# Moving half of the layers' rotary sums from GpSimd to VectorE in a kernel of four interleaved streams

## The chip, the cores and the metric

The kernel runs on one core of a Trainium2 chip. The metric is the device time of one execution in microseconds, as the median of the runs shown. The profile is of one execution.

## What is computed

The reference takes x of 16 sequences of 256 tokens with 128 features, all in float32, and adds two branches to it. The first is a normed attention block with 8 heads that share one k and one v. The second takes its input as 2 layers of local attention (8 heads of 64, windows of 64 tokens that look back one window) and a gated feed-forward part, each with a residual. The part that the change touches is this one of each layer:

```python
qkv = h @ wqkv
q, k, v = jnp.split(qkv, 3, axis=-1)
q = l2norm(q) * qs
k = l2norm(k) * ksc
q = q * cos * scale + rotate_half(q) * sin * scale
k = k * cos / scale + rotate_half(k) * sin / scale
o = local_attention(q, k, v)
```

The kernel turns first and norms afterwards: the norm's factor is one number per token and head, and so may come last.

## The kernel before, in words

The 16 sequences go through the core as four streams (s = 0 to 3), in four rounds (k = 0 to 3). A stream does one sequence in a round: the attention block, then for l = 0 and 1 a layer's attention and its feed-forward part, then a last norm. A sequence has two tiles of 128 tokens (t = 0 and 1). Each stream has its own buffers and two banks of PSUM, `BK[:, 0]` and `BK[:, 1]`; weights are shared.

Each engine's program is cut into steps (a `yield` ends one), and `TURNS` holds for every engine a string of digits: the stream whose next step is issued next (`run_streams`, L1192). Inside a stream the order of steps is fixed by the code; between streams it is fixed by this string. Engines start their instructions in the order issued, so a step that waits for a semaphore holds back all that stand behind it on its engine.

A layer's attention on one tile goes like this. TensorE projects q, k and v (`project`, L962) from the turned activations `xT`. ScalarE squares q and k from PSUM into `tc` (L485). VectorE forms the two rotary products of each, x times cosines into `ta` (L713) and the half-swapped x times sines into `tb` (L716). GpSimd adds them, q and k in one step each (L381). VectorE sums the squares by head (L721, twice: `squared_norms`) and takes a floor for them (L728, `sm`). GpSimd raises this to the power -0.5 (L385), and VectorE multiplies the sums of products by it (L735, `normed_qk`). TensorE transposes them (L858), ScalarE copies them out (L497), TensorE forms the scores (L995), VectorE their negated maximum (L742), ScalarE the exponentials (L508), VectorE the inverse of their sums (L747), GpSimd the product of the two (L392), TensorE turns them (L1038) and multiplies by v.

Some waits matter here. `tc` is one buffer per stream: the squares of tile 1's q (L485) wait until the sums of tile 0's squares are done, that is, for `sm` of tile 0 (L484). v is copied (L491) over the first tile's products in `tb`, so tile 0's copy waits for tile 0's sum of q and tile 1's copy for tile 0's sum of k (L490). SyncE moves part of v by DMA (L319) after the sum of tile 1's q. The bank of v must be copied out before the transposes of tile 0 use it (L970).

At the start of the program VectorE first waits for four loads (`scale_first_projections`, L555: the identity, a gain and two weights) and scales two weights, and then does stream 0's first statistics (`opening_stats`) and norm (`opening_normed`); GpSimd first fills 27 small constants, and all other engines wait for them. TensorE's first transposes wait for the same four loads and for the normed x, and the first projection for the scaled weights as well. The copy of the turned x out of PSUM for the layers is L476, in two halves of 64 partitions.

ScalarE needs a table for the exponential and another for the GELU (L541). A load of a table is put before the first instruction that needs the other one; copies and squares work with both.

Of the kernel before, what the change touches and what calls it, by code (L numbers as in the profile page):

```python
# [14 lines left out]
TOK = 256  # L15
TILES = TOK // P
# [54 lines left out]
def sandwich_kernel(nc: bass.Bass, x, norm_g, Wq, Wkv, Wout, out_norm_g, wqkv, q_scale, k_scale, wo,  # L71
# [4 lines left out]
    with ExitStack() as ctx:  # L76
# [143 lines left out]
        qk_rot = Signal("rotary_sum_ready", 2 * TILES * DEPTH)  # L220
# [44 lines left out]
        def _(sp):  # L265
# [39 lines left out]
            def parts(s, k):  # L305
                b = k * STREAMS + s

                def attention_block():
                    if k + 1 < ROUNDS:
                        yield  # L310
                        sp.wait_ge(x1_ready[s], x1_ready.at(k, 0))
                        sp.dma_start(xin[s][:, :, :], x_v[b + STREAMS]).then_inc(s_ld[s], 16)

                def layer_attention(l):
                    yield
                    sp.wait_ge(kv_sb[s], kv_sb.at(k, 1 + l * TILES + 1))
# [12 lines left out]
                return attention_block, layer_attention, layer_ffn, last_norm  # L329
# [6 lines left out]
        def _(pool):  # L336
# [12 lines left out]
            def parts(s, k):  # L349
# [61 lines left out]
        def _(act):  # L411
# [3 lines left out]
            def parts(s, k):  # L415
# [49 lines left out]
                def layer_attention(l):  # L465
# [85 lines left out]
        def _(dve):  # L551
# [37 lines left out]
            def parts(s, k):  # L589
# [39 lines left out]
                def attention_block():  # L629

                    if k == 0 and s == 0:
                        yield
                        scale_first_projections()
                    if k == 0:
                        yield
                        opening_stats(0)
                        yield
                        opening_normed(0)

# [64 lines left out]
                def layer_attention(l):  # L704
# [13 lines left out]

                    def squared_norms(t, part):
# [32 lines left out]
                    for t in range(TILES):  # L752
# [365 lines left out]
def nothing():  # L1118
# [6 lines left out]
        "121002331020331002113223103220123100123301230121302302132013"  # L1125
    ),
    "gpsimd": (
        "0123001122330000000110101012112100212221233231103333322122030300332003111111202022001212113333303121"
        "2022330330021231132232330000000110010120120112222212131311032323232333130303200010111320210200112221"
        "1130302231321203030313232311323220303300101010110010122100221222110132322333232313033033200100311011"  # L1130
        "1002022112112332302232321303133032201011332223030300000110110110102120121231123202233331332223203030"
        "320001111131002020222211232310133323210333321323"
    ),
    "scalar": (
        "0001021121020023001313001230101112302010102201011223130210133020330032020030220001012120013013103310"
        "0311200212100311202110111131322132213102132122302330320331332222022102022313203333130303332132200110"
        "2333110020012210011001211100020301001201111322332111133122212332233022222331323021322100321330303303"
        "0333103101000001201011311003232230212023210330132212222211320110032101303232002320302100003123010001"
        "3133000103022120130221013211121122111111221322113032120322322232030332233323023313303303311313020321"
        "2112030101000120021312100330021001210013020012013112113211312112212033023203223223220122020100121333"  # L1140
        "3033103333033103033201302212110121021211200310210320323013221112332120312003332233203303012010012101"
        "2031000110130030003201311120213002213011112211221112210223033222323220322303232233132301331013033333"
        "0031331031220102102010003311030210021001001132010012201111321232132132312122223133222202320223231330"
        "2330113333033100333201232110100200001110021221003101023300132131231321123210122002002303333220002132"
        "3100100221031013000001103313311113231212011002110211111221333223322023230212303022223322332022132013"
        "0133330330331301021223001201000100211032210003002203030122122011322221133221111131221310212330203310"
        "323332223312113333331333232223333"
    ),
    "vector": (
        "0001213200301012112233320301100000102000020010000131001000012112103121110211201103212223112123113203"  # L1150
        "1221032003330223332332212300103132233330221000033023132101020030322311101032121101100012202120103121"
        "1120222321130113332030233332223230112213321230330113010330100330020010212231132131131030323223222323"
        "2223032301330130000200120100001011000200031211301020112112101222222213122321111311321023100222233330"
        "2321323333002333013331333202001310210120020111100231310021113100002222031010022232231111312100113202"
        "0323322332133000233211221000130100130103333011233223123121231211233322002222232131033030333030213301"
        "2300101001000011131002111110002031200201201111122222323211202011230232322223332320312333332001133033"
        "3311033102303010202010131103201110023211100002030120311011132223211220221213333232032222333220032121"
        "1133003333013012330210321201020010120112121133332002232223232013013303330303131000020012001001010100"
        "1102012311010101322112111013322122131212030223202333312312233312223302200330223333101030323012030100"
        "2100112122010113000023113010202210232233222213121212102223131313021302333330202303131333100133301232"  # L1160
        "121120332231132233223333"
    ),
    "tensor": (
        "0021012102003013101320103202101012101020100332130120103020320311002002111200312022311313001121232002"
        "3201331010220131302332121103013101233123032010110320230202202322132130011313302323323011020313312221"
        "2122001101202320110300201233031013320213131131312323012300221122312013230000230031233113021301033032"
        "0101203112010330123223223323203010321022023121210332001012013211002300201231301201302231301100021223"
        "0221013223233112120011013113302123023112032032331232000023323102023131030133121122131102013301302022"
        "1212132100330120230200230331013210030123121113013110023232013230232120002100211112102331032130303233"
        "0312323230112212210203210101323220130120333300312120312003120113323230303101001201211211032201031032"  # L1170
        "0220310022130132002301132212110113033221233003221332322301002011233013001121330213303131332031202102"
        "0123122310302101220032031013302013200211323212331013132223112031202231202101332320002031303311123031"
        "2211030023012012301223010220103301033012233103012331210213010202011003323232001011232102103101223010"
        "3103132031231210332201100110122131332213231030310223302310002021222302301232003213113301031321202102"
        "0123322310021012321331002200302233022323030113122021313113021030123303110012202331211322313233131123"
# [53 lines left out]
```

## Time and profile before

| what | value |
|---|---|
| median of 3 runs | 1014.93 us (1014.56 to 1015.24) |
| the profiled execution, its own time | 1015.93 us |
| its span, first to last instruction | 1014.1 us |
| granted TensorE clock, mean | 0.995 |
| TensorE matmuls busy | 943.4 us (93%) |
| VectorE busy | 772.4 us (76%) |
| ScalarE busy | 766.8 us (76%) |
| GpSimd busy | 617.2 us (61%) |

The span is shorter than the execution's time by 1.8 us, which lie around it. The busy time of an engine is the union of its instructions' spans; those of TensorE's matmuls overlap their neighbours, so that 93% busy is not 93% of its peak.

### The profile page before, as it was taken

The page shows a single profiled execution, that of the slowest core. Times are in us where ns is not written, and L with a number is a line of the kernel's source. Part 1 is how long each engine was busy: PE and PEld are TensorE (multiplying, and loading weights), DVE is VectorE, ACT ScalarE, POOL GpSimd, SP SyncE. Part 2 cuts the span into 40 slices and gives each one's busy share as a digit, 9 for nine tenths or more (in the row PEclk, how much of TensorE's full clock was granted, in tenths as well). Part 3 has the DMA queues.
Part 4 walks back from the last instruction along what each step waited for, and adds up shares of the span by engine and source line. Part 5 has one row for each costly group of instructions (what it writes and reads, how often), then busy time and mean ns, then how long its engine had stood idle before and what let it go on. Part 6 is the DMA issues. An engine that isn't in the chain of part 4 may idle for free.

```text
span 1014.1 us, 24677 instructions
## 1 busy us (share of the span) xinstructions
PE 943.4 (93%) x9496; PEld 662.7 (65%) x9496; DVE 772.4 (76%) x2268; ACT 766.8 (76%) x2163; POOL 617.2 (61%) x479
## 2 busy tenths in 40 slices
PE   5999899999999999989899989999899999899996
PEld 3655677567766566757676557666676657576675
DVE  5387877987676887978764878796885788869876
ACT  4657687888666689799776578989886677698993
POOL 5237766885334676776631577587843465948861
PEclk9999999999999999999999999999999999999999
DMA  6001000000000000000000010000000001000000
GB/s 197 2 2 38 17 12 2 22 12 8 11 17 22 12 23 12 1 23 2 22 17 2 1 42 18 12 12 12 23 12 7 1 2 27 22 2 12 22 12 21
DMA packets 16374, 18.63 MB, mean 18 GB/s; under 512 B 4437, under 2 KB 11393, under 8 KB 16257
## 3 DMA queue, kind: packets, MB, share of 16 engines
q1 hardware_dynamic: 16257, 17.06, 6.4%
q8 instruction: 75, 1.23, 0.5%
q14 instruction: 42, 0.34, 0.1%
HBM read 6.56 MB, written 2.10 MB: 9 GB/s over the span
## 4 chain that ended last, share of the span: by engine, by line
PE 57%; ACT 26%; DVE 13%; issue 2%; POOL 0%; DMA 0%; SPq 0%; POOLq 0%; ACTq 0%; DVEq 0%
ACT ta L508 10%; PE ps L962 9%; PE ps L891 7%; PE ps L879 6%; PE ps L858 6%; PE ps L940 5%; PE ps L1094 5%; PE ps L1038 3%; PE ps L995 3%; PE ps L1107 3%; ACT ta L452 2%; DVE ta L713 2%; PE ps L1054 2%; DVE tb L716 2%; PE ps L1064 2%
## 5 line engine op out<-in xcount | busy, mean ns | idle before, releaser
L381 POOL TENSOR_TENSOR ta<-ta,tb 128x512 f32<-128x512 f32 x128 | 165.1, 1299 | 99.2 <-DVE tb L716 99.0
L962 PE MATMUL ps<-wqkv_s,xT 128*128 128x512 f32 x384 | 199.1, 615 | 9.5 <-DVE tb L716 5.5
L508 ACT ACTIVATE ta<-ps,nmax 128x128 f32<-128x128 f32 x512 | 182.8, 387 | 22.7 <-DVE nmax L742 21.8
L385 POOL TENSOR_TENSOR rn<-sm,halfpow 128x16 f32<-128x16 f32 x64 | 189.4, 2961 | 8.3 <-DVE sm L728 7.4
L392 POOL TENSOR_TENSOR ta<-ta,rsm 128x512 f32<-128x512 f32 x128 | 140.0, 1102 | 59.9 <-DVE rsm L747 59.7
L353 POOL TENSOR_TENSOR rstd<-arg,halfpow 128x2 f32<-128x2 f32 x80 | 58.0, 725 | 180.4 <-DVE arg L609 119.5
L508 ACT ACTIVATION_READ_ACCUMULATOR ta<-ps,nmax 128x1 f32 x512 | 115.9, 226 | 0.0
L742 DVE TENSOR_REDUCE nmax<-ps 128x4 f32<-128x512 f32 x128 | 84.6, 683 | 30.8 <-PE ps L995 30.2
L713 DVE TENSOR_TENSOR ta<-ps,tab 128x512 f32<-128x512 f32 x128 | 87.2, 682 | 25.5 <-ACT tc L485 25.0
L858 PE MATMUL ps<-ident,ta 128*128 128x128 f32 x672 | 98.9, 278 | 6.0 <-DVE ta L735 5.1
L858 PEld LDWEIGHTS ps<-ident,ta 128*128 128x128 f32 x672 | 76.7, 142 | 38.1 <-issue 16.6
L1094 PE MATMUL ps<-xT,w_s 128*128 128x256 f32 (+1 forms) x384 | 98.2, 386 | 1.7 <-ACT xT L535 1.4
L485 ACT ACTIVATE tc<-ps 128x512 f32<-128x512 f32 x128 | 76.7, 610 | 23.3 <-PE ps L962 16.0
L735 DVE TENSOR_TENSOR ta<-ta,rn 128x512 f32<-128x512 f32 x128 | 93.5, 757 | 0.0
L452 ACT ACTIVATE ta<-ps 128x512 f32<-128x512 f32 x128 | 71.6, 601 | 28.9 <-PE ps L940 28.5
L962 PEld LDWEIGHTS ps<-wqkv_s,xT 128*128 128x128 f32 x384 | 61.6, 191 | 43.6 <-issue 18.8
L716 DVE TENSOR_TENSOR tb<-ps,tab 128x512 f32<-128x512 f32 x128 | 87.0, 680 | 0.0
L1038 PE MATMUL ps<-ident,ta 128*128 128x128 f32 x512 | 78.3, 280 | 9.1 <-ACT ta L508 7.6
L721 DVE TENSOR_REDUCE ss<-tc 128x8 f32<-128x512 f32 x128 | 83.0, 672 | 0.0
L368 POOL TENSOR_TENSOR rn<-sm,halfpow 128x9 f32<-128x9 f32 x32 | 57.6, 1806 | 38.1 <-DVE sm L646 37.9
L523 ACT ACTIVATE tc<-ps 128x512 f32<-128x512 f32 x128 | 75.4, 619 | 7.0 <-PE ps L1038 6.8
L1038 PEld LDWEIGHTS ps<-ident,ta 128*128 128x128 f32 x512 | 56.9, 141 | 34.0 <-ACT ta L508 20.4
(118 smaller groups left out, 1977.4 us busy)
## 6 DMA issues: line engine op xcount, KB each, us to landing
tb<-tb SPq DMA_DIRECT2D x64, 128.0 KB, 2.3
xin<-in_L_attn_x_dram SPq DMA_DIRECT2D x16, 128.0 KB, 2.2
out_dram<-x SPq DMA_DIRECT2D x16, 128.0 KB, 1.8
wqkv_s<-in_L_ffn_wqkv_dram SPq DMA_DIRECT2D x2, 768.0 KB, 7.6
w_raw<-in_L_ffn_w_dram SPq DMA_DIRECT2D x1, 682.0 KB
wo_s<-in_L_ffn_wo_dram SPq DMA_DIRECT2D x1, 512.0 KB, 10.0
wq_s<-in_L_attn_Wq_dram SPq DMA_DIRECT2D x1, 256.0 KB, 3.1
wout_s<-in_L_attn_Wout_dram SPq DMA_DIRECT2D x4, 64.0 KB
```

The costliest lines, as they stand in the source:

```text
L381: pool.tensor_tensor(t1[s][:, t, this], t1[s][:, t, this], t2[s][:, t, this], ALU.add).then_inc(qk_rot[s], 1)
L385: pool.tensor_tensor(rn[s][:, t, :], sm[s][:, t, :], halfpow[:, 0:2 * HEADS], ALU.pow).then_inc(rn_ready[s], 1)
L392: pool.tensor_tensor(probs, probs, rsm[s][:, t, e, :].unsqueeze(2).broadcast_to([P, PAIRS, P]), ALU.mult).then_inc(pn_ready[s], 1)
L452: act.activation(pa[s][:, c % 2, e, :, :].rearrange("p b n -> p (b n)"), BK[:, e, :], ACT.Exp, scale=SIM_SCALE).then_inc(p_sb[s], 1)
L508: ins = act.activation(pb[s][:, t, e, c, :], BK[:, e, cols(c)], ACT.Exp, bias=nmax[s][:, t, e, c:c + 1], accum_out=psm[s][:, t, e, c:c + 1])
L713: dve.tensor_tensor(t1[s][:, t, this].rearrange("p (h d) -> p h d", d=DH), heads, cs, ALU.mult)
L716: dve.tensor_tensor(t2[s][:, t, this].rearrange("p (h b d) -> p h b d", b=2, d=DH // 2), turned, sn, ALU.mult).then_inc(qk_t[s], 1)
L735: dve.tensor_tensor(by_head(qk[s][:, t, this]), by_head(t1[s][:, t, this]), rn[s][:, t, part * HEADS:(part + 1) * HEADS].unsqueeze(2).broa ...
L858: ins = pe.transpose(dst[:, cols(c)], src[:, cols(c)], ident[:, :])
L962: return pe.matmul(BK[:, bank, :], shifted(t), wqkv_s[l][:, part * INNER:(part + 1) * INNER], start=True, stop=True)
L1038: ins = pe.transpose(BK[:, bank, cols(c)], pb[s][:, t, e, c, :], ident[:, :])
L1094: ins = pe.matmul(BK[0:n, c % 2, part * TOK:(part + 1) * TOK], w1_s[l][:, part * HID + c0:part * HID + c0 + n], xT[s][:, 1:TOK + 1], start ...
```

## The change

The rotary sum of k moves from GpSimd to VectorE, as a step of its own between the two sums of squares of the same tile; that of q stays on GpSimd. The semaphore `qk_rot` now counts the sums of q alone, and a new one, `k_rot`, those of k; the waits of SyncE, ScalarE and VectorE are adapted. The copy of the turned x (L476) is written in the order in which it lies in its target and so reads PSUM with a stride; before, it read in order and wrote with a stride. On VectorE the first stream's statistics and norm go ahead of the scaling of the first weights. All five strings of `TURNS` are new: of the same number of turns on SyncE, ScalarE and TensorE, 64 fewer on GpSimd, 64 more on VectorE. The diff without the strings:

```diff
--- before.py
+++ after.py
@@ -217,7 +217,8 @@
         out_ps = Signal("branch_out_in_psum", 1 + 2 * DEPTH)
         h_ready = Signal("residual_ready", 1 + 2 * DEPTH)
         qk_t = Signal("rotary_products_ready", 2 * TILES * DEPTH)
-        qk_rot = Signal("rotary_sum_ready", 2 * TILES * DEPTH)
+        qk_rot = Signal("q_rotary_sum_ready", TILES * DEPTH)
+        k_rot = Signal("k_rotary_sum_ready", TILES * DEPTH)
         mx_ready = Signal("negated_max_ready", 2 * TILES * DEPTH)
         rs_ready = Signal("inverse_sums_ready", 2 * TILES * DEPTH)
         pn_ready = Signal("probs_normed", 2 * TILES * DEPTH)
@@ -314,7 +315,7 @@
                 def layer_attention(l):
                     yield
                     sp.wait_ge(kv_sb[s], kv_sb.at(k, 1 + l * TILES + 1))
-                    sp.wait_ge(qk_rot[s], qk_rot.at(k, part_at(l, 1, 0)))
+                    sp.wait_ge(qk_rot[s], qk_rot.at(k, l * TILES + 1))
                     for e in range(2):
                         sp.dma_start(vm[s][half(e), :], v8[s][half(1 - e), e, :]).then_inc(s_dma[s], 16)
 
@@ -374,12 +375,10 @@
                 def layer_attention(l):
                     for t in range(TILES):
                         j = l * TILES + t
-                        for part in range(2):
-                            yield
-                            pool.wait_ge(qk_t[s], qk_t.at(k, part_at(l, t, part)))
-                            this = slice(part * INNER, (part + 1) * INNER)
-                            pool.tensor_tensor(t1[s][:, t, this], t1[s][:, t, this], t2[s][:, t, this],
-                                               ALU.add).then_inc(qk_rot[s], 1)
+                        yield
+                        pool.wait_ge(qk_t[s], qk_t.at(k, part_at(l, t, 0)))
+                        pool.tensor_tensor(t1[s][:, t, 0:INNER], t1[s][:, t, 0:INNER], t2[s][:, t, 0:INNER],
+                                           ALU.add).then_inc(qk_rot[s], 1)
                         yield
                         pool.wait_ge(ss_ready[s], ss_ready.at(k, TILES + j))
                         pool.tensor_tensor(rn[s][:, t, :], sm[s][:, t, :], halfpow[:, 0:2 * HEADS],
@@ -473,8 +472,8 @@
                     yield
                     act.wait_ge(xT_ps[s], xT_ps.at(k, 1 + 3 * l))
                     for e in range(2):
-                        ins = act.activation(xT[s][half(e), e:e + TOK].rearrange("p (n t) -> p t n", t=TILES),
-                                             BK[half(e), 1, 0:TOK].rearrange("p (t n) -> p t n", t=TILES), copy)
+                        ins = act.activation(xT[s][half(e), e:e + TOK].rearrange("p (n t) -> p n t", t=TILES),
+                                             BK[half(e), 1, 0:TOK].rearrange("p (t n) -> p n t", t=TILES), copy)
                     ins.then_inc(xT_sb[s], 1)
                     for t in range(TILES):
                         for part in range(2):
@@ -487,7 +486,9 @@
                     for t in range(TILES):
                         yield
                         act.wait_ge(qkv_ps[s], qkv_ps.at(k, qkv_at(l, t, 2)))
-                        act.wait_ge(qk_rot[s], qk_rot.at(k, part_at(l, 0, t)))
+                        act.wait_ge(qk_rot[s], qk_rot.at(k, l * TILES))
+                        if t:
+                            act.wait_ge(k_rot[s], k_rot.at(k, l * TILES))
                         act.activation(v8[s][:, t, :], BK[:, t, :], copy).then_inc(kv_sb[s], 1)
 
                     def turned_qk(t):
@@ -628,14 +629,14 @@
 
                 def attention_block():
 
+                    if k == 0:
+                        yield
+                        opening_stats(0)
+                        yield
+                        opening_normed(0)
                     if k == 0 and s == 0:
                         yield
                         scale_first_projections()
-                    if k == 0:
-                        yield
-                        opening_stats(0)
-                        yield
-                        opening_normed(0)
 
                     for t in range(TILES):
                         yield
@@ -716,6 +717,12 @@
                         dve.tensor_tensor(t2[s][:, t, this].rearrange("p (h b d) -> p h b d", b=2, d=DH // 2),
                                           turned, sn, ALU.mult).then_inc(qk_t[s], 1)
 
+                    def rotary_sum_of_k(t):
+                        this = slice(INNER, 2 * INNER)
+                        dve.wait_ge(qk_t[s], qk_t.at(k, part_at(l, t, 1)))
+                        dve.tensor_tensor(t1[s][:, t, this], t1[s][:, t, this], t2[s][:, t, this],
+                                          ALU.add).then_inc(k_rot[s], 1)
+
                     def squared_norms(t, part):
                         here = slice(part * HEADS, (part + 1) * HEADS)
                         sums = dve.tensor_reduce(ss[s][:, t, here, 0],
@@ -729,7 +736,10 @@
 
                     def normed_qk(t, part):
                         this = slice(part * INNER, (part + 1) * INNER)
-                        dve.wait_ge(qk_rot[s], qk_rot.at(k, part_at(l, t, part)))
+                        if part:
+                            dve.wait_ge(k_rot[s], k_rot.at(k, l * TILES + t))
+                        else:
+                            dve.wait_ge(qk_rot[s], qk_rot.at(k, l * TILES + t))
                         if part == 0:
                             dve.wait_ge(rn_ready[s], rn_ready.at(k, TILES + l * TILES + t))
                         dve.tensor_tensor(
@@ -753,9 +763,12 @@
                         for part in range(2):
                             yield
                             rotary_products(t, part)
-                        for part in range(2):
-                            yield
-                            squared_norms(t, part)
+                        yield
+                        squared_norms(t, 0)
+                        yield
+                        rotary_sum_of_k(t)
+                        yield
+                        squared_norms(t, 1)
                     for part in range(2):
                         yield
                         normed_qk(0, part)
```

Of the strings, the beginnings of two (before and after):

```diff
     "vector": (
-        "0001213200301012112233320301100000102000020010000131001000012112103121110211201103212223112123113203"
+        "0002132130001011221332203031100000012000001200000001100130000213211010121112111120011322222311112231"
...
     "tensor": (
-        "0021012102003013101320103202101012101020100332130120103020320311002002111200312022311313001121232002"
+        "0001321120200103101301202201031012101020100332130201030021310210020302112013020221133101301121232023"
```

## Rows read from the trace of the kernel before

**Rows 1.** The page, parts 1 and 2: busy time by engine, and the span in 40 slices.

```profile
span 1014.1 us, 24677 instructions
...
PE 943.4 (93%) x9496; PEld 662.7 (65%) x9496; DVE 772.4 (76%) x2268; ACT 766.8 (76%) x2163; POOL 617.2 (61%) x479
...
PE   5999899999999999989899989999899999899996
...
DVE  5387877987676887978764878796885788869876
```

**Rows 2.** The page, part 4: the chain that ended last, by engine and by line.

```profile
PE 57%; ACT 26%; DVE 13%; issue 2%; POOL 0%; DMA 0%; SPq 0%; POOLq 0%; ACTq 0%; DVEq 0%
ACT ta L508 10%; PE ps L962 9%; PE ps L891 7%; PE ps L879 6%; PE ps L858 6%; PE ps L940 5%; PE ps L1094 5%; PE ps L1038 3%; PE ps L995 3%; PE ps L1107 3%; ACT ta L452 2%; DVE ta L713 2%; PE ps L1054 2%; DVE tb L716 2%; PE ps L1064 2%
```

**Rows 3.** Waits, whole span: who waited for whom, us in total, times, longest.

```profile
POOL ta L381 <- DVE tb L716: 99.0, 37, 8.0
...
DVE y L613 <- POOL rstd L353: 9.9, 13, 0.8
...
ACT tc L485 <- DVE sm L728: 6.7, 7, 2.2
```

**Rows 4.** Groups by line and shape: busy us, mean ns, idle before and its releaser.

```profile
L385 POOL TENSOR_TENSOR rn<-sm,halfpow 128x16 f32<-128x16 f32 x64 | 189.4, 2961 | 8.3 <-DVE sm L728 7.4
...
L381 POOL TENSOR_TENSOR ta<-ta,tb 128x512 f32<-128x512 f32 x128 | 165.1, 1299 | 99.2 <-DVE tb L716 99.0
...
L735 DVE TENSOR_TENSOR ta<-ta,rn 128x512 f32<-128x512 f32 x128 | 93.5, 757 | 0.0
...
L721 DVE TENSOR_REDUCE ss<-tc 128x8 f32<-128x512 f32 x128 | 83.0, 672 | 0.0
```

**Rows 5.** Timeline of the opening: start us, us, engine and line.

```profile
3.58 0.12 POOL L346 MEMSET rsm<- 128x16 f32 x1
...
5.80 0.29 DVE L557 TENSOR_SCALAR wkv_s<-wkv_s,ng 128x128 f32<-128x128 f32 x1 [5.80 <-DMA wq_s<-in_L_attn_Wq_dram]
...
6.40 0.48 DVE L600 BATCH_NORM_STATS2 zst<-xin 128x6 f32<-128x128 f32 x2
...
8.25 0.61 DVE L613 SCALAR_TENSOR_TENSOR z<-xin,zmv,zrstd 128x128 f32<-128x128 f32 x2 [0.89 <-POOL zrstd L359]
...
8.78 0.48 DVE L600 BATCH_NORM_STATS2 zst<-xin 128x6 f32<-128x128 f32 x2
...
9.01 0.66 PE L858 MATMUL ps<-ident,z 128*128 128x128 f32 x2 [9.01 <-DVE z L613]
...
11.49 1.22 PE L913 MATMUL ps<-wkv_s,xT 128*128 128x128 f32 x4 [1.82 <-ACT xT L421]
```

**Rows 6.** DMA issues of the first 30 us: KB each, median us from issue to landing.

```profile
xin<-in_L_attn_x_dram SPq DMA_DIRECT2D x4, 128.0 KB, 3.0
```

**Rows 7.** The chain that ended last, three places: start us, us, what.

```profile
105.95 1.20 DVE ss L721 x2
...
806.37 1.20 DVE ss L721 x2
...
807.59 0.20 DVE sm L728
...
807.87 0.61 ACT tc L485
...
960.28 0.58 DVE ss L721
```

**Rows 8.** Line 735 alone: durations in ns, min/median/max, and starts.

```profile
L735 DVE TENSOR_TENSOR ta<-ta,rn x128: 635/682/1761, 69.8 to 978.7; 128x512 f32<-128x512 f32 x128
```

**Rows 9.** Groups by line and shape (columns as in rows 4): the turned copies and table loads.

```profile
L541 ACT ACT_TABLE_LOAD x32 | 41.1, 1283 | 0.6
...
L476 ACT ACTIVATE xT<-ps 64x256 f32<-64x256 f32 x64 | 25.7, 401 | 5.4 <-PE ps L858 5.0
...
L535 ACT ACTIVATE xT<-ps 128x256 f32<-128x256 f32 x32 | 12.8, 401 | 7.9 <-PE ps L858 7.7
```

More of the change, by code:

```diff
@@ L629, in attention_block @@
                 def attention_block():
-                    if k == 0 and s == 0:
-                        yield
-                        scale_first_projections()
                     if k == 0:
@@ L638, in attention_block @@
                         opening_normed(0)
+                    if k == 0 and s == 0:
+                        yield
+                        scale_first_projections()
                     for t in range(TILES):
@@ L1131 @@
-        "1002022112112332302232321303133032201011332223030300000110110110102120121231123202233331332223203030"
-        "320001111131002020222211232310133323210333321323"
+        "0213001123230000010101012120012212133213013313222332033200301111021000222110133330122231320330021112"
+        "3323223003000011010122001212221133110332223231333320001101320100201121102033322211320001332233113223"
+        "2300330110100100122100222111013232233322130333320101310100002121213212302212330313202330011123322300"
@@ L1133 @@
+        "330010101010121210102211330233132322220333032100113102000212223210113322310333233213"
     ),
     "scalar": (
[L1135 to L1147, printed above, removed]
+        "0001012131220200003130013101201211002101022010120113223310303033210002320002200010213021010033130311"
+        "0011232203110112020110112121133123211312320122330230320331223322022120202331213303333032331032010021"
@@ new lines @@
+        "3231310002011220011001121100020300011201131123322111312321223132203322232133322012320210321303303303"
+        "0333030010011001201101311002232330211202230303123221222211302110021301303032022200332100003110203013"
+        "0130000123320212121300113201121122111112122312311302120323222232033230233323203313303303313110320321"
+        "3101021201001020102211300330020121002101302010213201113113112211202313020323223223022132301022002113"
+        "3330133330033121030330103221121021021231210010033103012221312213221320321003333322330021300210102101"
@@ new lines @@
+        "0201030101100330032013122011030021321011112211221102122230313222323220322033232233133201330113033330"
+        "3013331312020101022010300133010120002010101132001012021111312313222132321122313223222230220232231330"
+        "2331103333033010023113132203102000100211010210013200123301032213112331122301120202003203333220001322"
+        "1310002021301013001100331003311113231201201101221011111133232223223022033032213022232322332012203302"
+        "1133330330331003120120231201000100210213020103003220030122122101322221133122111113321212102303303120"
@@ new lines @@
+        "3022332233232322222033230133010030002001200010000111002000011312110302120121011122222122213122232111"
+        "1311323110202022323333223033133323023033013331332302300010211010000210111120312130210113101000222202"
+        "0301232102222211131311001130230233322032233033232132012113013000100301021333011332223131121122132332"
+        "0230222221323310303303003321330123001001010000001131110021111110002031200202011221121221322212130220"
+        "1213023232222033332312333233332001133033331033110000312302020010110103123110230120110010123300011021"
@@ L1162 @@
+        "1113222232112021212223333322332022233332230021121313030333100313200223201130010120012112121132332033"
+        "0222223302301331303300313100000300210020100100110111200012131001111322112111103302221212312120230322"
+        "2203331332132233313232230223002233033310003132030120130002001011211220101213000013110310222210230322"
+        "2232221132211120222311301331322303333233200330113333100330231212311323223122303132213333"
     ),
     "tensor": (
-        "0021012102003013101320103202101012101020100332130120103020320311002002111200312022311313001121232002"
@@ L1175 @@
-        "0123322310021012321331002200302233022323030113122021313113021030123303110012202331211322313233131123"
+        "0001321120200103101301202201031012101020100332130201030021310210020302112013020221133101301121232023"
+        "2033011012021031302321213131030130123132032101002013230220212302032113213302312303313002103233112221"
+        "2122001101220320110020330130303032211213131313112323012301221103232021023000210323033213103100330310"
+        "1201201123010330123222233332201032023120021321201030210123023100110230201231130020132231031000212213"
@@ new lines @@
+        "2210130232233112120101301131302123023011232323031230020023323102032131330130211121310132013201032202"
+        "1212211300330120220230023103312301003031121131031001232321301323210002201120021222111133031030320331"
+        "3032233211230122201203210310130130103220233213032121032012030133132032310011300201211213102201031302"
+        "0223002013210130021032312212101013332212133001332232322310002011233013002131130123313031231320230102"
+        "0123133220101202100320210133032010302121332123231013132223112301202320212110332300200213303201311123"
@@ L1176 @@
+        "1213002023301220131201020201303301032203133013012312310210102020131033230232001011232110320102310211"
+        "3031320312312013023201100110121231331222133300303212302311002202022330012322102033113310301210230212"
+        "0122233123001021231330102200302023322323003113123022113111302301303032110012202331211322233132133113"
         "2332322232333333"
```

29 lines of the change are left out of this document (4 added, 25 removed).

## The prediction

> **What bounds the kernel now.** I read the page's busy times first. TensorE's matmuls are busy 93% of the span, VectorE and ScalarE 76% each, GpSimd 61%, and after the first slice TensorE never falls under eight tenths of one [rows 1]. So TensorE leads, and it idles 1014.1 - 943.4 = 70.7 us. The chain of work that ended last says what makes up the end: 57% TensorE, 26% ScalarE, 13% VectorE, and GpSimd rounds to nothing [rows 2]. VectorE's 13% are 132 us, so about 17% of its 772.4 busy microseconds lie on the chain. The kernel is a mesh of four streams in which each engine in turn is late; only TensorE is late often.
>
> Then I looked at the engine that is relieved. GpSimd waits 99.0 us for the products that it adds, and it is not waited for by much: the longest such wait, that of VectorE's norms for `rstd`, is 9.9 us [rows 3]. Its two kinds of work on q and k are the sum at 1299 ns and the power at 2961 ns [rows 4]. The engine that takes the work over has sums of squares at 672 ns and products with the inverse norms at 757 ns [rows 4].
>
> **The change part by part.** *The opening.* Today VectorE starts at 5.80 us, when the last of four loads lands, scales two weights, and only at 6.40 us takes stream 0's statistics; its normed x is written at 8.25 + 0.61 = 8.86 us, TensorE's first transpose starts at 9.01 and the first projection at 11.49 us [rows 5]. All of this is on the path: TensorE has nothing else. With the new order the statistics wait for x of stream 0 and GpSimd's constants alone. The last constant is written at 3.70 us; x was asked for at the very start and takes about 3.0 us [rows 5, 6]. So the statistics start at about 3.8 us, the normed x is there at 3.8 + (8.86 - 6.40) = 6.26 us, and the four loads are there by then. The scaling (6.40 - 5.80, some 0.6 to 0.7 us) ends near 7.0 us, in the shadow of the transposes and ScalarE's copy. The first projection starts at 6.26 + (11.49 - 8.86) = 8.9 us: **-2.6 us**. The other three streams' statistics follow the scaling 1.8 us earlier than now (8.78 - 7.0) [rows 5], so the gain is at least 1.8. Everything later hangs on what went before, and the later loads are far ahead of their use, so I let the shift reach the end: -1.8 to -2.6, taken at -2.6.
>
> *The sum of k on GpSimd.* 64 of the 128 sums go, 64 x 1.299 = 83 us of its 617. Its worth is small: nobody waits long for GpSimd, and k's sum is not due until the norm. It can only let a power or a `rstd` start earlier. I take 0 and bound it at half of the 9.9 us that VectorE waits for `rstd` [rows 3].
>
> *The sum of k on VectorE.* No row shows it. The nearest is L735: same shape, both inputs in SBUF, 0.757 us on average; its median is 682 ns, its range 635 to 1761 ns [rows 4, 8]. So 64 x 0.757 = 48 us more for VectorE, which goes from 76% to 81% busy (41 us at the shortest, 113 at the longest). What of it lies on the path has two readings. By the share of VectorE's work on the chain it is 48 x 0.17 = 8 us. By place: the new step stands between the two sums of squares of a tile, and behind the second stand `sm` and ScalarE's next squares. The chain runs through such a pair of L721 at eleven places between 106 and 960 us; in the one shown the two sums take 1.20 us, `sm` 0.20, and ScalarE's square starts at once [rows 7]. One more instruction there costs what one of the two takes on the chain, 0.6 us: 11 x 0.6 = **+6.7 us**. I take this one, since it names the places; the bounds are 0 (each sum falls into one of VectorE's idle stretches, 1014.1 - 772.4 = 242 us in all) and 8.
>
> The longest L735, 1761 ns, is 1.08 us over the median, about the length of one GpSimd product. So an instruction of VectorE with two SBUF inputs is now and then held up for one of GpSimd, and the average already holds this: 757 against 682 is 0.075 us a piece, 10 us over 128 [rows 8]. The new sums are of this kind and inherit it, 64 x 0.075 = 5 us, which is inside the 48; in return the old ones meet a quarter fewer GpSimd sums and products. I book these against each other. The Trainium skill (SBUF — State Buffer, Who interferes with whom) says that a VectorE instruction with two SBUF inputs contends with a GpSimd one that reads SBUF, and that the loser blocks for the whole instruction. By that rule a new sum could also be held for a whole power; the trace's maximum of 1761 ns shows no such case in 128.
>
> *The waits.* The v copy of tile 1 and VectorE's norm of k now wait for `k_rot`; both come after many other steps of the stream, and the sum that they wait for comes no later than before by more than the 0.7 us of one instruction. Behind SyncE's wait stands the move of v; it still waits for q's sum alone. Nothing on either side.
>
> *The turned copy.* L476 took 401 ns for 256 elements written with a stride, L535 takes 401 ns for 256 written in order [rows 9]. Reading with a stride instead gives 0.
>
> *The orders.* Following the new string of ScalarE, exponentials and GELUs alternate 66 times instead of 64, so two more table loads of 1283 ns each [rows 9]: 2.6 us on ScalarE, 26/76 of it on the chain, **+0.9 us**. For the rest the strings move most steps by about one place. This can move a sum of k to where VectorE idles and bring TensorE's next step nearer. No row prices it. Its ends are 0 and TensorE's idle time without the opening, 70.7 - 9 = 62 us. It has to do more than cover the 6.7, as VectorE's idle time is five times the added work and the norm of k is due only behind the power of 2961 ns. I take a part near the low end, an eighth: **-8 us**. That is a choice, and the weakest term.
>
> Sum: -2.6 + 6.7 + 0.9 - 8 = -3.0 us. The profiled execution took 1015.93 us (1014.1 of span and 1.8 around it); with the sum 1012.9. It stood 1.0 above the median of the runs, 1014.93, so the median becomes **1011.9 us**. A measurement of this kernel can tell a change of about 0.2%, 2 us, from none.
>
> **The rivals.** *k's sum is on the path and the orders give nothing back.* Place: between the two sums of squares of a tile, ahead of `sm`, from which ScalarE's squares, the next products and TensorE's next projection follow. Price: -2.6 + 6.7 + 0.9 = +5, so 1020 us, and slower than before. For it: the eleven places, the 6.7 us that ScalarE already waits for `sm` [rows 3], and a VectorE that is over eight tenths busy in many slices [rows 1]. Against it: those are places under the old orders. It decides once the orders return less than 5 us.
>
> *All of it cancels.* The opening's 2.6 us arrive, and the orders return two thirds of what k's sum costs: -2.6 + 6.7 + 0.9 - 4.5 = +0.5, 1015.4 us.
>
> *The orders are worth more.* TensorE gets back a quarter of its 62 us: -2.6 + 6.7 + 0.9 - 15.5 = -10.5, 1004.4 us. For it: 39% of the chain is ScalarE and VectorE, so there is room. Against it: GpSimd, the one engine relieved, was not what anybody waited for.
>
> *The opening doesn't carry.* Streams 1 to 3 start in another order, and TensorE could wait for them. Then it gives 0 instead of -2.6, and the forecast becomes 1014.5, no change.
>
> **How the numbers follow.** The forecast, between 1007 and 1012.9, gets 0.38. k's sum on the path, 1017 to 1022, gets 0.34. Cancelling and an opening that doesn't carry get 0.11 and 0.06, both within 2 us of now. Orders worth more get 0.11. So faster by over 0.2%: 0.38 + 0.11 = 0.49; the same: 0.17; slower: 0.34. The forecast stands at 1011.9. For 8 in 10 the range takes in most of the slower case, whose upper end uses 8 us for k's sum and -1.8 for the opening (1014.9 - 1.8 + 8 + 0.9 = 1022), cut to 1021, and goes down to 1003.5, near the case of orders worth more. Signs are mixed, so the likeliest case's own range, 1007 to 1012.9, stands beside it.
>
> **What would show each step.** The opening: the first projection near 8.9 us in the timeline. k's sum: 64 instructions of VectorE on the line of the new step, 0.68 to 0.76 us each, VectorE near 81% busy, GpSimd near 534 us. Its place: whether the chain that ended last has a sum of k between two sums of squares; if it does so ten times or more and the time is up, the first rival is right. The tables: 66 loads. The orders: TensorE's busy share over 93%, with fewer and shorter waits for products and exponentials. The forecast is wrong if the first projection still starts after 10 us, or if TensorE's idle time grows by more than 3 us beyond the opening.

## The result, and the profile after

The kernel after takes 1010.01 us (median of 12 runs, 1006.31 to 1013.03) against 1015.23 us before in the same session (12 runs, 1014.56 to 1016.03). The ratio is 0.9948, with a 95% interval of 0.9931 to 0.9964: faster by half a percent, 5.2 us. The profiled execution took 1012.96 us, with a span of 1011.2.

The runs of the kernel after spread far wider than those of before, and they do so by TensorE's mean granted clock: three at 0.999 took 1006.3 to 1006.7 us, five at 0.994 to 0.996 took 1007.9 to 1010.1, and four at 0.992 to 0.993 took 1012.9 to 1013.0. At 0.995 to 0.996, a clock that many runs of before had as well, the kernel after takes 1007.9 to 1010.1 us. Where differences of a few microseconds matter below, runs at the same granted clock are compared; a clock given beside a time is TensorE's mean of that run.

The page of the kernel after, from parts 1, 2 and 4 (lines left out are marked `...`), answers to [rows 1, 2]:

```profile
span 1011.2 us, 24678 instructions
## 1 busy us (share of the span) xinstructions
PE 945.5 (94%) x9496; PEld 665.1 (66%) x9496; DVE 797.1 (79%) x2332; ACT 764.6 (76%) x2165; POOL 539.3 (53%) x415
...
PE   6998899999999999989999989999899999899996
...
PE 52%; ACT 22%; DVE 22%; issue 2%; POOL 1%; POOLq 0%; DVEq 0%; ACTq 0%
```

VectorE's busy time rose by 24.7 us, not 48: the sums of k take 46.4 us, and its other instructions got shorter or overlap more. Its share of the chain that ended last rose from 13% to 22%. GpSimd lost 78 us. TensorE's idle time fell from 70.7 to 65.7 us.

The opening, in the timeline of the kernel after (start, us, engine, line), answers to [rows 5]:

```profile
3.72 0.49 DVE L601 BATCH_NORM_STATS2 zst<-xin 128x6 f32<-128x128 f32 x2 [3.72 <-POOL rsm L347]
...
5.58 0.61 DVE L614 SCALAR_TENSOR_TENSOR z<-xin,zmv,zrstd 128x128 f32<-128x128 f32 x2 [0.89 <-POOL zrstd L360]
...
6.34 0.66 PE L871 MATMUL ps<-ident,z 128*128 128x128 f32 x2 [6.34 <-DVE z L614]
7.09 1.28 ACT L420 ACT_TABLE_LOAD   x1 [7.09 <-PE ps L871]
...
8.82 1.22 PE L926 MATMUL ps<-wkv_s,xT 128*128 128x128 f32 x4 [1.82 <-ACT xT L420]
```

The statistics wait for GpSimd's last constant, as said, and the first projection (the last line) starts at 8.82 us instead of 11.49.

Groups by line and shape of the kernel after (busy us, mean ns, idle before) answer to [rows 4, 9]; L384 is the power, L745 the product with the inverse norms, L723 the new sum, L475 the turned copy:

```profile
L384 POOL TENSOR_TENSOR rn<-sm,halfpow 128x16 f32<-128x16 f32 x64 | 191.2, 2989 | 54.7 <-DVE sm L735 54.6
...
L745 DVE TENSOR_TENSOR ta<-ta,rn 128x512 f32<-128x512 f32 x128 | 88.9, 724 | 0.5 <-POOL rn L384 0.5
...
L723 DVE TENSOR_TENSOR ta<-ta,tb 128x512 f32<-128x512 f32 x64 | 46.4, 725 | 0.0
...
L542 ACT ACT_TABLE_LOAD x33 | 42.3, 1283 | 0.6
...
L475 ACT ACTIVATE xT<-ps 64x256 f32<-64x256 f32 x64 | 24.3, 380 | 10.6 <-PE ps L871 10.1
```

GpSimd now idles 54.7 us ahead of the power, for `sm`, where it idled 8.3 before: the power no longer queues behind the sum of k. In the chain that ended last the new sum stands where the prediction put it, between two sums of squares (L728) and ahead of `sm` (L735). Here is one place (start, us, what), to be held against [rows 7]:

```profile
106.62 0.59 DVE ss L728
107.21 0.60 DVE ta L723
107.81 0.61 DVE ss L728
108.42 0.02 issue
108.44 0.04 DVE sm L735
```

The chain goes through 24 sums of k, 16.0 us of it. Yet the time fell.

### The profile page after: what moved, and what is told of

It reads as the page before. It is cut to its first block, busy times and chain, and to the rows that moved or that the text cites. A ratio compares the mean times of both kernels' runs of the same rounds, so it can differ in the third digit from the quotient of the medians.

```text
span 1011.2 us, 24678 instructions
## 1 busy us (share of the span) xinstructions
PE 945.5 (94%) x9496; PEld 665.1 (66%) x9496; DVE 797.1 (79%) x2332; ACT 764.6 (76%) x2165; POOL 539.3 (53%) x415
## 4 chain that ended last, share of the span: by engine, by line
PE 52%; ACT 22%; DVE 22%; issue 2%; POOL 1%; POOLq 0%; DVEq 0%; ACTq 0%
ACT ta L509 9%; PE ps L975 7%; PE ps L904 7%; PE ps L871 5%; PE ps L953 5%; PE ps L892 5%; PE ps L1107 5%; DVE tb L717 3%; DVE ta L714 3%; PE ps L1051 3%; DVE ss L728 3%; PE ps L1120 3%; DVE nmax L752 2%; PE ps L1008 2%; DVE ta L745 2%
## 5 line engine op out<-in xcount | busy, mean ns | idle before, releaser
L384 POOL TENSOR_TENSOR rn<-sm,halfpow 128x16 f32<-128x16 f32 x64 | 191.2, 2989 | 54.7 <-DVE sm L735 54.6
L380 POOL TENSOR_TENSOR ta<-ta,tb 128x512 f32<-128x512 f32 x64 | 84.7, 1326 | 77.1 <-DVE tb L717 76.7
L871 PEld LDWEIGHTS ps<-ident,ta 128*128 128x128 f32 x672 | 76.6, 142 | 32.2 <-issue 14.3
L745 DVE TENSOR_TENSOR ta<-ta,rn 128x512 f32<-128x512 f32 x128 | 88.9, 724 | 0.5 <-POOL rn L384 0.5
L728 DVE TENSOR_REDUCE ss<-tc 128x8 f32<-128x512 f32 x128 | 86.0, 672 | 0.0
L1051 PEld LDWEIGHTS ps<-ident,ta 128*128 128x128 f32 x512 | 58.0, 141 | 37.9 <-ACT ta L509 17.7
```

The lines of the kernel that those rows point to most:

```text
L384: pool.tensor_tensor(rn[s][:, t, :], sm[s][:, t, :], halfpow[:, 0:2 * HEADS], ALU.pow).then_inc(rn_ready[s], 1)
L728: sums = dve.tensor_reduce(ss[s][:, t, here, 0], by_head(sq[s][:, part * INNER:(part + 1) * INNER]), AX_X, ALU.add)
L745: dve.tensor_tensor(by_head(qk[s][:, t, this]), by_head(t1[s][:, t, this]), rn[s][:, t, part * HEADS:(part + 1) * HEADS].unsqueeze(2).broa ...
L871: ins = pe.transpose(dst[:, cols(c)], src[:, cols(c)], ident[:, :])
L1051: ins = pe.transpose(BK[:, bank, cols(c)], pb[s][:, t, e, c, :], ident[:, :])
```

## The experiments

**The opening alone, and undone.** The first kernel is the one before with the scaling moved behind, all strings as they were; the other is the one after with it moved back.

```diff
                     if k == 0:
                         yield
                         opening_stats(0)
                         yield
                         opening_normed(0)
+                    if k == 0 and s == 0:
+                        yield
+                        scale_first_projections()
```

> The kernel before with one edit: on VectorE stream 0's first statistics and norm ahead of the scaling of the first weights; all strings as before. Theory A (the opening's shift is carried to the end): first projection near 8.8 us instead of 11.49, time 2.6 us under before (1012.6). Theory B (the opening's gain is lost, since the other streams or a later wait take it up): under 1 us of difference.

> The kernel after with the scaling of the first weights ahead of stream 0's statistics, as before. Theory A (the opening shifts everything by the same amount): 2.3 to 2.7 us over after at the same granted clock. Theory B (the other streams' new order takes the delay up): under 1 us over after.

Alone: 1013.06 us, ratio 0.9978 (0.9969 to 0.9986), 2.3 us faster. Held instruction by instruction against the trace of before, TensorE is 2.7 us early at the first, 2.0 from the first attention block on, and still 2.0 at the last: the shift is rigid. Undone: 1008.8 us at a clock of 0.999 (after: 1006.4) and 1015.6 at 0.992 (after: 1012.9), 2.4 and 2.7 us. The first projection starts at 8.83 us alone and at 11.20 undone. Theory A both times, with 2.0 to 2.3 us alone where 2.6 were expected.

**Old orders, k's sum on VectorE.** From the kernel before; the sum shares a step with the second sum of squares, so that VectorE's string needs no change, and GpSimd's loses the 64 turns.

```diff
                         for part in range(2):
                             yield
+                            if part:
+                                rotary_sum_of_k(t)
                             squared_norms(t, part)
```

> The kernel before with k's rotary sum on VectorE, in one step with the second sum of squares and ahead of it; its 64 turns are taken out of GpSimd's string, all other strings as before. Theory A (the move costs and the new orders pay for it): 5 to 8 us slower than before (1020 to 1023). Theory B (the move itself pays, as GpSimd was late): at or under before (1015 or less).

1053.33 us, ratio 1.0375 (1.036 to 1.0389): 38 us slower, nearly five times the most that theory A allowed. The move costs, and theory B is out, but my price was wrong. Its page, parts 1 and 4:

```profile
PE 955.2 (91%) x9496; PEld 666.3 (63%) x9496; DVE 813.8 (77%) x2332; ACT 770.2 (73%) x2163; POOL 544.0 (52%) x415
...
PE 39%; DVE 33%; ACT 24%; issue 3%; DMA 0%; POOL 0%; SPq 0%; POOLq 0%; ACTq 0%; DVEq 0%
ACT ta L509 10%; PE ps L903 6%; DVE ss L728 5%; PE ps L870 5%; DVE ta L714 5%; DVE tb L717 5%; PE ps L952 4%; DVE ta L723 4%; PE ps L891 3%; PE ps L974 3%; DVE ta L745 3%; PE ps L1106 3%; DVE nmax L752 3%; PE ps L1050 2%; PE ps L1119 2%
```

VectorE is busy 77% and yet holds a third of the chain. The chain runs through 50 of the 64 sums of k, 38.9 us, where the chain of before ran through eleven of their places. The sums themselves are longer here than in the kernel after, 851 ns against 725, as 17 of them take over 1 us (4 after):

```profile
L723 DVE TENSOR_TENSOR ta<-ta,tb 128x512 f32<-128x512 f32 x64 | 54.5, 851 | 0.0
```

That is 8 us more of VectorE's time under the old orders; what holds such an instruction up is shown below, with the sum on no engine.

**New orders, k's sum on GpSimd.** From the kernel after; VectorE's string loses the 64 turns, GpSimd's gets them as far ahead of each power as they stood before.

> The kernel after with k's sum back on GpSimd: its turns are taken out of VectorE's string and put into GpSimd's, as many places ahead of the power of the same tile as in the kernel before; opening and all other orders as after. Theory A (the orders pay, the move costs): at or under the kernel after, 1003 to 1010. Theory B (the move pays): 1012 or more, near before less the opening's 2.6 us. If the new orders are fitted to the move, it is slower than after although the move costs under the old orders.

1022.28 us, ratio 1.0069 (1.0057 to 1.0082). That is 12 us slower than after and 7 slower than before: neither theory's number, but the last sentence. Part 4 of its page, the chain:

```profile
PE 59%; ACT 16%; DVE 14%; POOL 8%; issue 3%; POOLq 0%; DVEq 0%; ACTq 0%
PE ps L963 9%; PE ps L892 8%; ACT ta L508 6%; PE ps L859 6%; PE ps L880 5%; PE ps L1095 5%; PE ps L941 5%; PE ps L1039 4%; POOL rn L385 3%; PE ps L996 3%; PE ps L1108 3%; DVE ta L735 3%; PE ps L1065 2%; PE ps L1055 2%; POOL ta L381 2%
```

GpSimd, which rounds to nothing in the chain of before, has 8% of this one. I read this as new orders that count on an early power and an early sum. GpSimd's 64 turns were put back by a rule and not laid anew, so a better string for this placement isn't ruled out.

**k's sum on no engine, old orders.** From the experiment with the old orders; GpSimd does q's alone, the rotary sum of k is left out, and what waited for it waits for the products instead (these lines aren't shown).

```diff
                             yield
-                            if part:
-                                rotary_sum_of_k(t)
                             squared_norms(t, part)
```

> The kernel with the old orders and k's sum on no engine: GpSimd does q's alone, VectorE's norm of k takes the first product (the rotary sum of k is left out of the computation). It prices the relief of GpSimd by itself. Theory A (nobody waits for GpSimd): 1012 to 1015.5. Theory B (GpSimd's 83 us held the others up): 1008 or less.

1018.57 us, ratio 1.0028 (1.0017 to 1.0039). Removing 64 GpSimd instructions and adding none made the kernel 3 us slower; no theory had that. Held against the trace of before, TensorE's delay arises in four jumps, 0.8 us at 400 us, 0.6 at 460, 1.7 at 720 and 1.0 at 920, of which about 1 us is regained elsewhere. At 720 us stands this, VectorE's and GpSimd's timelines in turn:

```profile
719.98 0.40 DVE L757 RECIPROCAL rsm<-psm 128x4 f32<-128x4 f32 x2
720.30 2.96 DVE L745 TENSOR_TENSOR ta<-ta,rn 128x512 f32<-128x512 f32 x2
```

```profile
720.23 2.49 POOL L391 TENSOR_TENSOR ta<-ta,rsm 128x512 f32<-128x512 f32 x2 [0.26 <-DVE rsm L757]
```

In the trace of before, the same two products take 1.28 us, since GpSimd was late: it was at a power until 720.07 us, then at a small one, and began its products only at 720.97:

```profile
719.16 1.28 DVE L735 TENSOR_TENSOR ta<-ta,rn 128x512 f32<-128x512 f32 x2
```

```profile
717.17 2.90 POOL L385 TENSOR_TENSOR rn<-sm,halfpow 128x16 f32<-128x16 f32 x1
720.04 0.96 POOL L353 TENSOR_TENSOR rstd<-arg,halfpow 128x2 f32<-128x2 f32 x1
720.97 2.48 POOL L392 TENSOR_TENSOR ta<-ta,rsm 128x512 f32<-128x512 f32 x2
```

2.96 - 1.28 = 1.68 us, the whole jump. The other three stand at the same kind of place: a product of L745 that takes 0.68 us in the trace of before takes 1.5 to 1.8 beside a GpSimd product or sum. At 460 us:

```profile
458.90 1.57 DVE L745 TENSOR_TENSOR ta<-ta,rn 128x512 f32<-128x512 f32 x1
```

```profile
458.88 1.05 POOL L391 TENSOR_TENSOR ta<-ta,rsm 128x512 f32<-128x512 f32 x1
```

So an engine relieved starts earlier, and here it starts into VectorE's products with two SBUF inputs. The Trainium skill (SBUF — State Buffer, Who interferes with whom) says that such an instruction contends with a GpSimd one that reads SBUF, and calls the port pair that they share an exclusive lock. For products and sums the trace agrees: at all four places the held product ends 0.54 to 0.55 us after GpSimd's (460.47 after 459.93 us here). For powers it doesn't: in the trace of before, 30 of the 128 products of L735 lie wholly within one of GpSimd's powers of 2.9 us, and none of them takes over 0.71 us. A hold behind a whole power, which the prediction considered, didn't occur among them.

**Its size, its place.** Half of k's sum with the old orders (the columns INNER to INNER + INNER/2, the first edit; the rest of k's sum is left out); the whole sum behind `sm` with the old orders, in the same step; the whole sum behind `sm` with the new orders, for both tiles (the second edit), for tile 0 and for tile 1 alone.

```diff
-                        this = slice(INNER, 2 * INNER)
+                        this = slice(INNER, INNER + INNER // 2)
```

```diff
                         yield
-                        rotary_sum_of_k(t)
-                        yield
                         squared_norms(t, 1)
+                        yield
+                        rotary_sum_of_k(t)
```

> The kernel with the old orders and k's sum on VectorE between the two sums of squares (1053.3 us), with half of the columns: the sum of k's other half is left out of the computation. An instruction of this size takes about 0.42 us instead of 0.72, 19 us less on VectorE in all. Without any sum of k these orders took 1018.6. Theory A (under the old orders nearly every microsecond of VectorE reaches the end, in proportion): 1034 to 1041. Theory B (an instruction more costs as such, through the waits in which it stands, and its length matters little): 1045 or more. Theory C (VectorE's idle time takes short ones up): 1027 or less.

> The kernel with the old orders and k's sum on VectorE (1053.3 us), but the sum behind the second sum of squares and sm, in the same step. Theory A (k's sum costs by delaying sm and so ScalarE's squares): at least half of the 38 us goes, 1034 or less. Theory B (each instruction more on VectorE delays all that is queued behind it, wherever it stands): 1045 to 1056.

> The kernel after with k's sum behind the second sum of squares and sm instead of between the two sums; strings as after. Theory A (its place delays sm and ScalarE's squares): 2 to 5 us faster than after (1005 to 1008), and ScalarE's waits for sm fall from 15.8 us to under 10. Theory B (only VectorE's added time matters, wherever it stands): within 1.5 us of after.

> The kernel after with k's sum behind the second sum of squares for tile 0 alone (where ScalarE's squares wait for sm); tile 1 as after. With both tiles so it took 1010.7 us at a granted clock of 0.999, where after took 1006.4. Theory A (the strings are fitted to the place, and tile 0's place is what matters): 1009 to 1012 at a clock of 0.999. Theory B (tile 0's is the better place, tile 1's the worse): 1004 to 1006 at that clock.

> The same for tile 1 alone, where only GpSimd's power waits for sm. Theory A (only tile 0's place matters): within 1 us of after at the same granted clock (1006 to 1007.5 at 0.999). Theory B: 1009 or more at that clock.

| k's sum on VectorE | old orders: median (clocks) | new orders, at a clock of 0.998 to 0.999 |
|---|---|---|
| left out | 1018.6 us (0.994 to 0.997) | |
| half, between the squares | 1034.8 us (0.990 to 0.995) | |
| whole, between the squares | 1053.3 us (0.987 to 0.992) | 1006.4 us (after) |
| whole, behind `sm` | 1039.1 us (0.991 to 0.998) | 1010.7 us |
| behind `sm` for tile 0 alone | | 1008.5 us |
| behind `sm` for tile 1 alone | | 1009.4 us |

Under the old orders the cost goes with the size: 16 us for the first half, 18.5 for the second (theory A). VectorE's busy time rises by 27 and 43.7 us against the kernel without the sum. So 0.6 of the first half's busy time reaches the end, all of what the second adds, and 0.8 of the whole.

The place matters: behind `sm`, 14 of the 38 us go by the medians, and about 10 between runs at the same clock of 0.991 to 0.992 (1042.7 us against 1052.7 and 1053.4). That is less than the half that theory A asked for, more than theory B allowed.

Under the new orders the sign is the other way: behind `sm` is 4.3 us slower at the same clock, which neither theory had (the medians, 1010.8 and 1010.0 us, hide it, as most runs with the sum behind `sm` had 0.999), and each tile alone is 2 to 3 us slower. For tile 0 alone that lies below the range of its theory A and above that of B. Tile 1's `sm` is awaited by GpSimd alone, so theory A of the last run falls, and its theory B holds. With both tiles behind, ScalarE's waits for `sm` did nearly vanish (after, then this run; us in total, times, longest), and still the time rose:

```profile
ACT tc L484 <- DVE sm L735: 15.8, 11, 4.8
```

```profile
ACT tc L484 <- DVE sm L735: 1.3, 3, 0.6
```

The same squares now waited 24.4 us for TensorE's projections instead of 15.2. A wait that is taken away there is in good part only replaced by another. Neither of the two places is the better one as such; each was better under one set of orders.

**The turned copy.** The kernel after with the two patterns of L475 as before.

> The kernel after with the copy of the turned x as it was (read in order, written with a stride). Theory A (a stride costs nothing on either side): the line's mean stays within 10 ns of 401 ns and the time within 1.5 us of after. Theory B (the contiguous write is faster): the line falls back by 50 ns or more and the time is 1.5 to 3 us over after (64 instructions).

The line goes from 380 to 402 ns:

```profile
L475 ACT ACTIVATE xT<-ps 64x256 f32<-64x256 f32 x64 | 25.7, 402 | 10.7 <-PE ps L871 10.2
```

That is 64 x 0.022 = 1.4 us of ScalarE's time. The time is 1010.84 us against 1010.01, ratio to before 0.9955 (0.9937 to 0.9972), and 1013.8 and 1014.4 us against 1012.9 at a clock of 0.992. So about 1 us, within the noise of the medians. For the time that is theory A. The line is within 10 ns of 401 again, as it said, but the new writing is 22 ns shorter, so the stride isn't free on both sides; the 50 ns of theory B are out.

**A version that beats both.** One activation of a single column at the start of ScalarE's program draws the first table load, which stands at 7.09 us on the opening's path, ahead of all waits.

```diff
             copy, square = ACT.Copy, ACT.Square
+            act.activation(nmax[0][:, 0, 0, 0:1], ones[:, 0:1], copy)
```

> The kernel after with one activation of a single column at the start of ScalarE's program, so that its first table load (1.28 us, now between the first transpose and the copy of x at 7.09 us) comes before anything waits for it. Theory A (the opening is on the path, rigidly): first projection near 7.5 us instead of 8.82, time 1.2 to 1.3 us under after at the same granted clock. Theory B (something else is ready as late): under 0.5 us.

Its timeline:

```profile
0.73 1.28 ACT L413 ACT_TABLE_LOAD   x1 [0.73 <-PEq L1228]
...
7.49 1.23 PE L927 MATMUL ps<-wkv_s,xT 128*128 128x128 f32 x4 [0.47 <-ACT xT L421]
```

The projection starts 1.33 us earlier. The median is 1006.54 us, ratio to before 0.9913 (0.9901 to 0.9925); at a clock of 0.999 it takes 1005.0 us against 1006.4, 1.4 us less. Theory A, a little over its 1.2 to 1.3.

## Why the prediction came out as it did

The forecast was 1011.9 us, within 1003.5 to 1021.0; measured were 1010.0. The range and the direction held. That the total is near is luck: two terms, each five to six times too small, stand against each other.

- *The opening*, -2.6: the first projection came at 8.82 for 8.9, the time fell by 2.3 alone and rose by 2.4 to 2.7 undone. The mechanism and the size were right. I had let it reach the end rigidly, and that is what the traces show.
- *The sum of k on VectorE*, duration 0.757 us each: measured 725 ns after, 851 under the old orders. Its price on the path was the step that failed. I charged eleven places of 0.6 us, +6.7 (it should read 6.6), with an upper bound of 8. Under the old orders the measured price is 38 us, or 35 against the kernel without the sum. The chain that ended last is one path; with the sums in place another ended last, through 50 of the 64. I read this as many paths nearly as long as the longest, which no run tests by itself. VectorE's 242 us of idle time took up two fifths of the first half's busy time and none of what the second half added. The reading by share (17% of VectorE's time on the chain) has the same fault.
- *The orders*, -8, named as the weakest term: measured, from 1053.3 us to 1010.0 less the opening's 2.3 and the copy's 1, they return about 40 us. In these runs they are of value for this placement alone; with the sum back on GpSimd the kernel is 7 us over before, although the new opening and copy save some 3.
- *Relief of GpSimd*, taken at 0 with a gain as its only bound: with the old orders it cost 3 us, since earlier GpSimd products and sums collide with VectorE's. That the new sums' collisions and the fewer old ones cancel held roughly after: the new sums stand 43 ns over the median of L735, 682, and the products with the inverse norms fell from 757 (L735) to 724 ns (L745). Under the old orders it did not hold, with sums of 851 ns.
- *The turned copy*, taken at 0: the line got 20 ns shorter, about 1 us in all.
- *The tables*: 33 loads at L542 instead of 32, 66 in all, as counted; what they cost was not measured by itself.
- The signs that I asked for: 64 new instructions with a mean of 0.725 us came, within 0.68 to 0.76; TensorE's matmuls were busy 93.5% for 93.0, and its weight loads waited 11.6 us for VectorE's products (14.3 before) and 17.7 for exponentials (20.4); VectorE was at 79%, not 81%; GpSimd at 539 us for 534; the chain went through 24 sums of k, well over ten, and the time was not up. That sign, which should have told for the first rival, told nothing.
- The first rival (1020 us) needed orders that return less than 5 us. They returned eight times that.
- One reading of the rows was wrong and changes nothing: TensorE falls under eight tenths also in the last slice, to six.

What stays open is which of the new orders do it: no run mixes new and old strings.

## What to carry to other kernels

Where all engines follow a written order, don't read the price of an added instruction from the chain that ended last, nor from the engine's share of it. Here the two gave 7 and 8 us where 35 to 38 were measured, 0.8 to 0.9 of the busy time added; until new orders are laid, count on a price of that kind, and judge the move only together with them. An added, removed or moved step and the orders are one change: old orders with the sum of k on GpSimd and on VectorE took 1015 and 1053 us, new orders (with the new opening and copy) 1022 and 1010. The opening is the exception: where the first projection moved by 2.4 to 2.7 us, the time moved by 2.3 to 2.7, and where it moved by 1.3, by 1.4; so look there for waits and table loads first.

## What the runs showed of the hardware

The time of the kernel after depends on where TensorE's granted clock falls. In its profiled run (mean 0.993) it fell twice early on. The stretches around it (from and to, length, then the busy us of TensorE's matmuls, its weight loads, VectorE, ScalarE and GpSimd with their counts, then the granted clock, of which 1.00 is 2.4 GHz and 0.50 is 1.2 GHz, the DMA share and GB/s):

```profile
88.00:91.50 3.50, 1.77 (x13) 1.09 (x14) 3.31 (x16) 3.45 (x12) 3.46 (x2) 1.00 0.00 0
91.50:94.90 3.40, 3.40 (x12) 1.53 (x9) 3.33 (x9) 1.87 (x8) 1.39 (x2) 0.50 0.00 0
94.90:122.20 27.30, 23.98 (x263) 16.44 (x262) 22.81 (x69) 18.93 (x62) 15.76 (x12) 1.00 0.11 26
122.20:132.40 10.20, 10.20 (x46) 8.15 (x46) 5.70 (x28) 2.88 (x5) 6.27 (x5) 0.50 0.00 1
```

TensorE's matmuls were busy 1.77 of the 3.50 us ahead of the first fall, and 23.98 of the 27.30 us ahead of the second. Runs of the same kernel at a mean of 0.999 took 6.5 us less (1006.4 against 1012.9), nearly half of the 13.6 us spent at 1.2 GHz; this kernel has no trace of such a run. Why the clock falls in some runs of a program and less in others was not found. The second surprise is the collision above: two products of VectorE took 2.96 us instead of 1.28 beside two of GpSimd's, while 30 products that ran beside a power were not held at all.
